# A ViT layer on one core: integer weights cast in their transfers from GpSimd's queue, and six matmuls moved ahead of four transposes

**Trace summary.** One profiled execution on the slowest core, in us unless ns is written; L12 is line 12 of the kernel. 1 busy time (PEld: TensorE's weight loads), 2 busy tenths in 40 slices (PEclk: granted clock), 3 DMA queues, 4 the chain that ended last, 5 costly groups with the idle time before them and its releaser, 6 DMA issues.

```text
span 134.4 us, 5241 instructions
## 1 busy us (share of the span) xinstructions
PE 122.1 (91%) x2203; PEld 109.5 (82%) x2203; DVE 98.3 (73%) x245; ACT 88.7 (66%) x221; POOL 78.2 (58%) x86
## 2 busy tenths in 40 slices
PE   6998799999999999999989798999699999999910
PEld 2495699998978999998978687988699999999910
DVE  1497846795999968779998989783845696575582
ACT  0976974699898959599995766778342743727200
POOL 0004692609928769069683282959895746557622
PEclk9999999999999999999999999999999999999997
DMA  4999994000000000000000000000000001102022
GB/s 136 283 375 422 423 419 160 0 5 2 5 7 0 5 5 5 0 5 5 0 5 5 5 0 7 7 0 7 0 5 0 0 0 32 51 0 78 5 83 78
DMA packets 4344, 8.84 MB, mean 66 GB/s; under 512 B 480, under 2 KB 3168, under 8 KB 4320
## 3 DMA queue, kind: packets, MB, share of 16 engines
q1 hardware_dynamic: 3312, 7.57, 15.2%
q10 hardware_dynamic: 1008, 0.92, 2.1%
HBM read 7.43 MB, written 1.05 MB: 63 GB/s over the span
## 4 chain that ended last, share of the span: by engine, by line
PE 54%; DVE 15%; ACT 14%; issue 5%; DMA 4%; POOL 4%; SPq 2%; POOLq 1%; ACTq 0%; DVEq 0%
PE bank L765 48%; DMA raw<-in_wqkv 4%; POOL rs_y L303 2%; ACT qx L340 2%; ACT wx L340 2%; SPq L231 2%; PE bank L940 2%; ACT split_hi L340 2%; DVE sc L715 1%; ACT sc L451 1%; DVE hT_lo L605 1%; PE bank L962 1%; ACT lo_abs L434 1%; DVE qk_cos L642 1%; DVE o_norm L672 1%
## 5 line engine op out<-in xcount | busy, mean ns | idle before, releaser
L261 POOL TENSOR_TENSOR split_lo<-x_f,split_hi 128x256 fp32r<-128x256 f32 x39 | 29.1, 770 | 16.7 <-ACT split_hi L340 16.6
L303 POOL TENSOR_TENSOR rs_y<-var,minus_half 128x17 f32<-128x17 f32 (+2 forms) x10 | 25.4, 2536 | 10.6 <-DVE var L663 8.8
L340 ACT ACTIVATE split_hi<-x_f 128x256 fp32r<-128x256 f32 (+2 forms) x34 | 16.7, 503 | 8.2 <-DVE x_f L514 6.7
L765 PEld LDWEIGHTS bank<-kx,qx 64*64 64x64 f32 x512 | 15.6, 135 | 1.1 <-issue 0.5
L765 PE MATMUL bank<-kx,qx 64*64 64x32 f32 x512 | 16.4, 220 | 0.0
L371 ACT ACTIVATE x_f<-bank 128x256 f32<-128x256 f32 x24 | 9.0, 383 | 9.7 <-PE bank L765 9.7
L514 DVE TENSOR_TENSOR x_f<-x_f,bank 128x256 f32<-128x256 f32 x24 | 9.7, 417 | 6.4 <-ACT x_f L371 6.4
L765 PE MATMUL bank<-h1T_hi,gate_hi 128*128 128x256 f32 x48 | 13.4, 302 | 0.4 <-issue 0.4
L340 ACT ACTIVATE qx<-bank,small_sb 128x256 f32<-128x256 f32 x32 | 12.7, 509 | 0.0
L765 PE MATMUL bank<-h1T_hi,up_hi 128*128 128x256 f32 x48 | 12.5, 283 | 0.0
L765 PE MATMUL bank<-h1T_lo,gate_hi 128*128 128x256 f32 x48 | 12.5, 280 | 0.0
(11 more groups left out here) (108 smaller groups left out, 324.9 us busy)
## 6 DMA issues: line engine op xcount, KB each, us to landing
x_f<-in_x SPq DMA_DIRECT2D x3, 768.0 KB, 7.4
out_tokens<-x_f SPq DMA_DIRECT2D x7, 128.0 KB, 1.8
x_f<-in_x SPq DMA_DIRECT2D x6, 128.0 KB, 4.3
raw<-in_tok_w ACTq DMA_DIRECT2D x6, 128.0 KB, 4.5
raw<-in_wqkv SPq DMA_DIRECT2D x2, 384.0 KB, 5.9
raw<-in_w_gate SPq DMA_DIRECT2D x1, 768.0 KB, 9.0
raw<-in_w_up SPq DMA_DIRECT2D x1, 768.0 KB, 10.3
raw<-in_w_down SPq DMA_DIRECT2D x1, 768.0 KB, 9.9
```

Of the source, the lines that this page charges most:

```text
L261: return nc.gpsimd.tensor_tensor(dst, a, b, ALU.subtract)
L303: nc.gpsimd.tensor_tensor(rs_y[:, of], var[:, of], minus_half[:, of], ALU.pow).then_inc(roots_ready, 1)
L340: return nc.scalar.activation(dst, src, ACT.Copy, **kw)
L765: return nc.tensor.matmul(dst, a, b, start=first, stop=last)
```

**Starting point.**

| what | before |
|---|---|
| device time, median of 3 runs | 136.62 us (136.32 to 136.94) |
| profiled execution | 136.47 us, span 134.4 us |
| PE matmul busy | 122.1 us (91%) |
| DVE busy | 98.3 us (73%) |
| ACT busy | 88.7 us (66%) |
| POOL busy | 78.2 us (58%) |
| granted TensorE clock, mean | 0.993 |
| HBM read | 7.43 MB |
| shares of the chain that ended last | PE 54%, DVE 15%, ACT 14%, DMA 4%, POOL 4% |

**Task.**

```python
patches = patchify(val, 16)                               # (64, 16, 768)
h = einsum('nld,md->nlm', patches, W) + b                 # model width 256
# attention: 32 half heads of width 8, rope on q and k
q = rope(h @ Wq) * scaling; k = rope(h @ Wk); v = h @ Wv
probs = softmax(q @ k^T)                                  # (b, 32, 16, 16)
w = probs[:, :, 0] - lam * probs[:, :, 1]                 # 16 heads
attn = rmsnorm(w @ v) * subln_g * (1 - LAMBDA_INIT)
h = layernorm(h + attn @ Wo)
# feed-forward; w_gate, w_up (768, 256) and w_down (256, 768) are int32
wg, wu, wd = (w.astype(fp32) * (1 / 127) for w in (w_gate, w_up, w_down))
h = layernorm(h + (silu(h @ wg^T) * (h @ wu^T)) @ wd^T)
```

**Patch.** The three weight transfers move from SyncE's queue to GpSimd's, and cast int32 to fp32 on the way, so that ScalarE's second copy of each half weight (in place, int32 to fp32) is gone and the first one reads fp32. They stand on GpSimd after the low part of the second patches' first half. The six products of low weights with the second pair's patches, output half 0, move from step -1 to step -2, which puts them ahead of the rope transposes of group 0 in TensorE's list.

```diff
-        ffn_i = [a.bitcast(I32) for a in ffn_f]
@@ patches_in(t)
             if t == -2:
-                return (1, 0, ("hi",)), (1, 1, ("hi",))
+                return (1, 0, ("hi", "w_lo")), (1, 1, ("hi",))
             if t == -1:
-                return (1, 0, ("w_lo", "x_lo")), (1, 1, ("w_lo", "x_lo"))
+                return (1, 0, ("x_lo",)), (1, 1, ("w_lo", "x_lo"))
@@ sync
-            for n, w in enumerate((w_gate, w_up, w_down)):
-                if n == 1:
-                    sp.wait_ge(first_hi_ready, 2 * k_tok)
-                    sp.wait_ge(first_lo_ready, 2 * k_tok)
-                if n == 2:
-                    for ready in wqkv_hi_ready:
-                        sp.wait_ge(ready, 1)
-                    sp.wait_ge(wqkv_lo_ready, k_model)
-                sp.dma_start(ffn_i[n], w).then_inc(ffn_in[n], 16)
@@ gpsimd
+            def weights_in(n, w):
+
+                pool.dma_start(ffn_f[n], w).then_inc(ffn_in[n], 16)
...
             last.then_inc(x_lo_ready, 1)
+            weights_in(0, w_gate)
+            pool.wait_ge(first_hi_ready, 2 * k_tok)
+            pool.wait_ge(first_lo_ready, 2 * k_tok)
+            weights_in(1, w_up)
+            for ready in wqkv_hi_ready:
+                pool.wait_ge(ready, 1)
+            pool.wait_ge(wqkv_lo_ready, k_model)
+            weights_in(2, w_down)
             for t in range(first_step, last_step + 1):
@@ scalar, weights_hi(n)
-                copy(ffn_hi[w][:, piece], ffn_i[w][:, piece])
-                copy(ffn_f[w][:, piece], ffn_i[w][:, piece]).then_inc(ffn_hi_ready, 1)
+                copy(ffn_hi[w][:, piece], ffn_f[w][:, piece]).then_inc(ffn_hi_ready, 1)
```

**Outcome.** The edit saved 1.1% of the run time.

The changed kernel takes 135.28 us (median of 6 runs, 135.14 to 135.76) against 136.96 us for the kernel before, run beside it (136.32 to 137.36). The ratio is 0.9891, with a 95% interval from 0.9871 to 0.9911: 1.1% faster, or 1.5 us (1.2 to 1.8). The two medians by themselves lie 1.7 us apart; in what follows a gain in us is the ratio times the time before, unless it is called a difference of medians.

A forecast was written before the change was run, and what follows sets the result against it. The prediction took TensorE's ordered list (PE 91% busy) to bound the kernel, with short stretches held up by ScalarE or VectorE. It summed 0.7 + 0.4 + 0.6 = 1.7 us, so 136.6 - 1.7 = 134.9 us, range 134.0 to 136.5.

The forecast's parts named there:

- the products: TensorE ahead of group 0's rope transposes: six low weight products (0.72 us) fill the 0.69 us idle hole, gaining 0.7 us.
- the copies near 40 us: ScalarE's in-place copy on the chain before TensorE's wait at 40.36 us (0.37 us) vanishes, gaining 0.4 us.
- the copies near 60 us: ScalarE's in-place copy at 64.8 us, before TensorE's wait for v_all and later ones for wx, vanishes, gaining 0.6 us.
- The transfers cost nothing: Transfers start near 16 us; w_gate in by 21 to 22 us, before ScalarE wants it at 22.69; no cost.
- The slower kernel that I had named: GpSimd's queue slow, w_gate 4 us late at 26.7 us, TensorE still over 2 us: about 137.6 us; slower: chance 0.12.

**Why the prediction was right, and where one term was not.**

The prediction was 134.9 us, from 0.7 us for the products, 0.4 us for the copies near 40 us, and 0.6 us for the copies near 60 us. The kernel took 135.28 us. The direction, the range and two of the three places of the gain were right; the third term was not there, and the second was larger than I put it. That the sum of 1.7 us came so near the measured 1.5 us is in part luck: 0.6 us too much and some 0.25 us too little partly cancel.

**The main cause.** Two holes of TensorE (stretches in which it waited) were closed, one of 0.73 us by moving six products into it and one of 0.65 us by leaving out a single copy of ScalarE, 1.4 us together, on a kernel whose time is TensorE's ordered list (91% busy) almost everywhere else. The whole change is worth 1.5 us (1.2 to 1.8).

**The first hole, 0.73 us: right.** TensorE waited 0.69 us for rope ahead of the transposes of group 0 (at 16.26 us in the profile before). The six low weight products, whose operands had long been ready, take 0.72 us, and they now run in it. From those transposes to the scores of group 0 it takes 4.86 us instead of 5.59 us. With the order alone changed, the same stretch is 4.85 us, and the kernel took 135.84 us against 136.91 us (ratio 0.9915, 0.9889 to 0.9942). In the changed kernel the later stretches give back no more than 0.1 us of it.

**The second hole, 0.65 us: right place, put at 0.4 us.** The copy of w_gate's second half (0.89 us at 30.52 us) stood ahead of exp of group 1 on ScalarE. Behind exp came VectorE's softmax and rope, then two waits of TensorE, 0.25 us for rope at 39.58 us and 0.37 us for hT_lo, the low part of the patch embedding, at 40.36 us. In the kernel before:

```profile
30.52 0.89 ACT L340 ACTIVATE raw<-raw 128x768 f32<-128x768 int32 x1
...
33.52 0.69 DVE L709 TENSOR_REDUCE row_sum<-sc 128x32 f32<-128x512 f32 x1 [1.30 <-ACT sc L451]
...
39.58 0.42 PEld L901 LDWEIGHTS bank<-small_sb,qk_cos 128*128 128x128 f32 x4 [0.25 <-DVE qk_cos L642]
```

I counted only the wait for hT_lo; both lie on the same chain, and their sum is what went. The copy took 0.74 us of ScalarE (from 30.52 to 31.26 us), of which 0.60 us shows in VectorE's wait: without the copy it waited 0.70 us for exp in place of 1.30 us, and the stretch from the scores of group 0 to the weighted values near 42 us shrank from 20.83 to 20.18 us. With that one copy put back into the changed kernel the stretch was 20.81 us and the kernel took 136.05 us (changed kernel: 135.28 us); with the other five put back and this one left out it was 20.18 us and 135.06 us.

**The later copies, 0.6 us: wrong, they are worth nothing.** I read the chain of waits, which passed through such a copy at 64.76 us on its way to TensorE's 0.6 us wait for v_all, as if the copy held v_all, the projected values that ScalarE copies out of PSUM. It did not. In the profile before, ScalarE's backlog with the copy in it ended just as TensorE's output transposes came through, so the chain could be drawn through either:

```profile
64.66 0.83 ACT L340 ACTIVATE raw<-raw 128x768 f32<-128x768 int32 x1
...
65.53 0.44 PE L940 MATMUL bank<-small_sb,o_norm 128*128 128x128 f32 x2
...
66.27 0.39 ACT L340 ACTIVATE onT_f<-bank 128x256 f32<-128x256 f32 x1
```

onT_f, ScalarE's copy of what those transposes deliver, started 0.74 us after TensorE's output transposes with the copy (66.27 and 65.53 us) and without it (65.43 and 64.69 us), and in the changed kernel ScalarE stands idle for 0.68 us where the copy was. The wait for v_all stayed at 0.61 us. With the two copies of w_down put back the kernel took 135.26 us against 135.28 us.

**The transfers cost nothing: right.** GpSimd spent 0.74, 0.54 and 0.55 us on the three issues, 1.8 us in all, and the low parts of the third patches started at 17.87 us instead of 16.69 us (0.5 us of this is the later start of the whole profile); GpSimd then still waited 1.27 us for ScalarE ahead of the low part of w_gate. w_gate was issued at 16.07 us and landed 4.8 us later, at 20.9 us, and ScalarE read it at 22.42 us; I had put the landing at 21 to 22 us. The slower kernel that I had named, with w_gate 4 us late, did not come about: ScalarE has no wait for a transfer there. With the three transfers on GpSimd's queue but int32 unchanged, and both copies kept, the kernel took 136.61 us against 136.91 us (ratio 0.9989, 0.9969 to 1.0008) and the three transfers landed 4.8, 7.5 and 8.8 us after their issues, as the casting ones do. That the cast has to go by GpSimd's queue is what the Trainium skill says ("DMA: Bandwidth & Descriptors", section "SWDGE vs HWDGE vs iDMA": a cast during a DMA is tied to GpSimd's software-generated descriptors). The same page gives a fit for one such DMA ("Anatomy of one DMA — SWDGE (gpsimd) path": about 2.0 us and the bytes at 436 GB/s), which as an estimate makes 3.8 us for 0.79 MB; measured were 4.8 us. This case does not test the fit, as w_gate was not alone: its first packets moved 1.4 us after the issue began, and by its landing the three transfers together had moved 1.2 MB.

**What stays open.** The single profiles of before and after differ by only 0.9 us in span, since the projection weights landed 0.5 us later in the one of after. Over eight kernels the copy that follows that landing started between 9.53 and 10.20 us, later on the whole where the weights are cast by transfers, though these are issued only near 16 us. The times leave little room for a cost there: casting transfers without the copies are 0.70 us faster, by the medians, than int32 transfers with them, and the copies alone explain 0.65 us. The order alone and the casting part alone, timed each for itself, gave 1.2 and 1.1 us, more than their 0.73 and 0.65 us in the traces and more together than the whole change; no row explains the surplus, and the intervals are 0.7 us wide. The changed kernel's own 1.5 us is also the lowest of its kind: with both holes closed just the same, it gained 1.7 us with w_down's copies put back and 2.1 us with five copies put back, each by its ratio to the kernel before. So the ratios of near-identical kernels scatter by some 0.5 us, and the sizes of the two holes rest on the traces.

**What to carry to other kernels.**

Work taken off a helper engine is worth what the next wait of the bounding engine behind it shrinks, summed over all waits of that chain (here 0.65 us for a copy of 0.74 us, and nothing for five others); ask for each instance whether the helper then merely waits for the bounding engine in its place. A chain of waits drawn from one trace does not answer that where two releasers end within a few hundredths of a microsecond: look at the idle time of the helper after the piece, and at the lag to the producer that it serves. Products whose operands are ready early are worth moving into a hole of just their length.

**What the runs showed of the hardware.**

No cost of the cast in a transfer can be seen: 0.79 MB from int32 to fp32 and from int32 to int32 landed after the same 4.8 us, and one issue on GpSimd's queue held GpSimd for 0.53 to 0.74 us.

VectorE's addition with both inputs in SBUF and GpSimd's subtractions, which read SBUF, held each other up. The rope addition of group 1 on VectorE, beside six subtractions of GpSimd; the same addition one group later, begun 0.04 us ahead of six more of them; and again one group later, with GpSimd idle (changed kernel):

```profile
17.87 4.20 POOL L251 TENSOR_TENSOR split_lo<-x_f,split_hi 128x256 fp32r<-128x256 f32 x6
20.93 1.70 DVE L643 TENSOR_TENSOR qk_cos<-qk_cos,qk_sin 128x512 f32<-128x512 f32 x1
...
29.71 0.69 DVE L643 TENSOR_TENSOR qk_cos<-qk_cos,qk_sin 128x512 f32<-128x512 f32 x1
29.75 4.71 POOL L251 TENSOR_TENSOR split_lo<-x_f,split_hi 128x256 fp32r<-128x256 f32 x6 [4.24 <-ACT split_hi L342]
...
37.88 0.69 DVE L643 TENSOR_TENSOR qk_cos<-qk_cos,qk_sin 128x512 f32<-128x512 f32 x1
```

Begun in the midst of the subtractions, the addition took 1.70 us (1.24 us at 20.47 us in the kernel before) against 0.69 us alone. Begun ahead of them, it took its 0.69 us, and GpSimd paid: the first of the six took 1.25 us, and the six 4.71 us against 4.20 us. VectorE's sum over a row, with one input in SBUF, took 0.69 us at 32.65 us, beside the same subtractions, and 0.69 us at 25.88 us without them. This agrees with the Trainium skill ("SBUF — State Buffer", section "SBUF: two separate sides"), where a VectorE operation with two SBUF inputs and a GpSimd operation that reads SBUF need the same pair of ports, which the one that starts first holds for its whole instruction. The slow addition cost nothing here, as TensorE needed the result only after 23 us.
